# A two-layer graph network on one core: slot one-hots and prefix scan in four pieces, and the logit bias written into PSUM by ScalarE

## What was changed

Five things change in the passes.

- The bias matmul goes. ScalarE copies the float32 row `b_edge` into the bank of tile `kk + 2` at the head of its step `kk` (`seed`), when VectorE has read that bank's last tile; TensorE then accumulates onto it, and waits for `seeded` where it waited for `logit_ready`.
- `slots`, one operation over 32 tiles in step 19, becomes four of 8 tiles in steps 21, 23, 25 and 26.
- `scan`, one operation in step 12, becomes four in steps 12 to 15; `mask` becomes two; what follows moves by two steps.
- `place` moves from steps 21 and 29 to 9 and 13.
- The second and third normalisation of the node block move by one step on VectorE, and ScalarE's two square roots of one step are parted over steps 21 and 23.

The set-up loses the making of `b_parts` and gains four matmuls that open the banks.

```diff
@@ TensorE
                     if kk % 2 == 0:
-                        pe.wait_ge(o["logit_ready"], p * TILES + (kk - EB + 2 + LOG0))
+                        pe.wait_ge(o["seeded"], p * TILES + (kk + 2))
                     y = banks[kk % EB][:, 0:D + 2]
                     f0 = kk % (2 * EB)
-                    mm(y, feats[:, f0 * P:(f0 + 1) * P], w_edge[:], start=True, stop=False)
-                    mm(y, ones_bf[:], b_parts[:], start=False, stop=True).then_inc(o["y_ready"], 1)
+                    mm(y, feats[:, f0 * P:(f0 + 1) * P], w_edge[:], start=False, stop=True, skip_group_check=True
+                       ).then_inc(o["y_ready"], 1)
...
-                            pe.wait_ge(o["slot_ready"], w + 1)
+                            pe.wait_ge(o["slot_ready"], w * 4 + 4)
...
+                for b in range(EB):
+                    ins = mm(banks[b][:, 0:D + 2], ones[:], w_edge[:], start=True, stop=True)
+                ins.then_inc(o["primed"], 1)
                 n = count_of(pe)
@@ ScalarE
+                AHEAD = 2
+                def seed(p, kk):
+                    act.wait_ge(o["logit_ready"], p * TILES + (kk - EB + 1 + LOG0))
+                    s.copy(banks[kk % EB][:, 0:D + 2], b_edge[:]).then_inc(o["seeded"], 1)
...
-                node = {4: take_s, 6: deviation(0), 10: take_h0, 12: layer(0), 15: layer(1), 18: layer(2), 22: deviation(1, 2),
+                node = {4: take_s, 6: deviation(0), 10: take_h0, 12: layer(0), 15: layer(1), 18: layer(2), 21: deviation(1), 23: deviation(2),
                         28: take_x1, 31: take_p}
                 def body(p):
                     for kk in range(TILES):
+                        seed(p, kk + AHEAD)
                         if kk in (8, 16):
...
+                act.wait_ge(o["primed"], 1)
+                for kk in range(AHEAD):
+                    seed(0, kk)
@@ VectorE
-                def scan(p):
-                    wait_alone(dve, (o["tri_kept"], p + 1))
-                    flat = "p b t -> p (b t)"
-                    v.tensor_tensor_scan(upto[:].rearrange(flat), keep[:].rearrange(flat), hf[:].rearrange(flat), 0.0, ALU.mult,
-                                         ALU.add).then_inc(o["scanned"], 1)
...
+                SCANS = tuple(NB * U * n // 4 for n in range(5))
+                def scan(p, n):
+                    if n == 0:
+                        wait_alone(dve, (o["tri_kept"], p + 1))
+                    flat, piece = "p b t -> p (b t)", slice(SCANS[n], SCANS[n + 1])
+                    v.tensor_tensor_scan(upto[:, piece, :].rearrange(flat), keep[:, piece, :].rearrange(flat), hf[:, piece, :].rearrange(flat),
+                                         0.0, ALU.mult, ALU.add).then_inc(o["scanned"], 1)
...
-                def slots(p):
-                    wait_alone(dve, (o["ranked"], p * 2 + 2), (o["sorted"], p * U + U))
-                    v.tensor_tensor(in_pairs(slot[:]), pairs_over(one_up[:], TILES), over_pairs(rank_two[:], P), ALU.is_equal
-                                    ).then_inc(o["slot_ready"], 1)
+                SLOT_TILES = TILES // 4
+                def slots(p, n):
+                    if n == 0:
+                        wait_alone(dve, (o["ranked"], p * 2 + 2), (o["sorted"], p * U + U))
+                    tiles = slice(n * SLOT_TILES, (n + 1) * SLOT_TILES)
+                    v.tensor_tensor(in_pairs(slot[:, tiles, :]), pairs_over(one_up[:], SLOT_TILES), over_pairs(rank_two[:, tiles, :], P),
+                                    ALU.is_equal).then_inc(o["slot_ready"], 1)
...
-                node = {5: add_x, 6: first_norm, 11: residual(0), 14: residual(1), 17: residual(2), 20: out_sum, 21: out_norm, 23: last_norm,
+                node = {5: add_x, 6: first_norm, 11: residual(0), 14: residual(1), 17: residual(2), 20: out_sum, 22: out_norm, 24: last_norm,
                         30: table}
...
-                        if kk in (21, 29):
-                            place(p, (21, 29).index(kk), e)
+                        if kk in (9, 13):
+                            place(p, (9, 13).index(kk), e)
...
-                        if kk == 12:
-                            scan(p)
-                        if kk == 13:
-                            mask(p)
-                        if kk in (15, 16):
-                            fold_blocks(p, kk - 15)
-                        if kk == 17:
+                        if 12 <= kk < 16:
+                            scan(p, kk - 12)
+                        if kk in (14, 16):
+                            mask(p, kk // 2 - 7)
+                        if kk in (17, 18):
+                            fold_blocks(p, kk - 17)
+                        if kk == 19:
                             rank_of(p)
-                        if kk == 18:
+                        if kk == 20:
                             rank_pairs(p)
-                        if kk == 19:
-                            slots(p)
+                        if kk in (21, 23, 25, 26):
+                            slots(p, (21, 23, 25, 26).index(kk))
```

More of the change, by code:

```diff
@@ L456, in build @@
             w_edge = sb("w_edge", [P, D + 2], F32, ctx)
-            b_parts = sb("b_parts", [P, D + 2], BF16, ctx)
+            b_edge = sb("b_edge", [P, D + 2], F32, ctx)
             row = {n: sb(f"row_{n}", [P, D], F32, ctx)[:] for n in
@@ L520, in build @@
                 "slot_ready", "tagged_ready", "sorted", "rows_ready", "at_ready", "summed", "hot_ready",
-                "picked_ready", "tot_ready", "base_ready", "rel_ready", "go_ready", "keys_ready", "folded", "packed", "turned", "parts_ready")}
+                "picked_ready", "tot_ready", "base_ready", "rel_ready", "go_ready", "keys_ready", "folded", "packed", "turned", "parts_ready", "seeded", "primed")}
             rows_out = sem("rows_out", ctx)
@@ L865, in _ @@
                 flat = "p t n -> p (t n)"
-                junk, part_f = hot[0][:].rearrange(flat)[:, 0:D], hot[0][:].rearrange(flat)[:, 0:D + 2]
-                b_edge = hot[1][:].rearrange(flat)[:, 0:D + 2]
-                part_bf = unused[:, 0, :]
+                junk = hot[0][:].rearrange(flat)[:, 0:D]
                 link(v.memset(tab[:], 1.0))
@@ L896, in _ @@
                     link(v.tensor_scalar(t[:, D + 1:D + 2], t[:, D:D + 1], -1.0, None, ALU.mult))
[L898 to L904, removed]
                 v.memset(rstd[:], 0.0).then_inc(consts, 1)
@@ L923, in totals, with mask @@
                     v.tensor_tensor(fold[:, :, 0:wide], low, high, ALU.add).then_inc(o["folded" if n < 2 else "tot_ready"], 1)
-                def scan(p):
-                    wait_alone(dve, (o["tri_kept"], p + 1))
-                    flat = "p b t -> p (b t)"
-                    v.tensor_tensor_scan(upto[:].rearrange(flat), keep[:].rearrange(flat), hf[:].rearrange(flat), 0.0, ALU.mult,
-                                         ALU.add).then_inc(o["scanned"], 1)
-                def mask(p):
-                    wait_alone(dve, (o["scanned"], p + 1))
-                    v.tensor_tensor(upto[:, :, 1:L + 1], upto[:, :, 1:L + 1], hf[:, :, 1:L + 1], ALU.mult).then_inc(o["masked"], 1)
+                SCANS = tuple(NB * U * n // 4 for n in range(5))
[5 more added lines that the diff above has]
+                                         0.0, ALU.mult, ALU.add).then_inc(o["scanned"], 1)
+                def mask(p, n):
+                    wait_alone(dve, (o["scanned"], p * 4 + (n * 2 + 2)))
+                    piece = slice(SCANS[n * 2], SCANS[n * 2 + 2])
+                    v.tensor_tensor(upto[:, piece, 1:L + 1], upto[:, piece, 1:L + 1], hf[:, piece, 1:L + 1], ALU.mult
+                                    ).then_inc(o["masked"], 1)
                 HALF_NB = NB - NB // 2
@@ L939, in fold_blocks @@
                 def fold_blocks(p, n):
-                    wait_alone(dve, (o["masked"], p * 3 + n + 1))
+                    wait_alone(dve, (o["masked"], p * 4 + n + 2))
                     lo, many, hi = (U * m for m in FOLDS[n])
@@ L945, in rank_of @@
                 def rank_of(p):
-                    wait_alone(dve, (o["masked"], p * 3 + 3))
+                    wait_alone(dve, (o["masked"], p * 4 + 4))
                     with nc.allow_low_precision(reason="one whole number; those over 128 only have to stay over it"):
@@ L1153, in _ @@
                 dve.sem_inc(o["summed"], SUM0)
-                dve.sem_inc(o["slot_ready"], 1)
+                dve.sem_inc(o["slot_ready"], 4)
                 dve.sem_inc(nx["s"], 1)
```

## What the kernel has to compute

```python
edge_index = jnp.stack([src, dst])
x = _layernorm(x + layer0(x, edge_attr_64, src, dst, ...))
x = _layernorm(x + layer1(x, edge_attr_128, edge_index, ...))

def layer0(nodes, edges, senders, receivers, ...):
    messages = concatenate([nodes[senders], edges], -1) @ W_message
    agg = segment_sum(messages, receivers, num_segments=n)
    h = layer_norm(relu(agg) + nodes) * scale + bias
    return layer_norm(nodes + relu_mlp_skip(h, W0, W1, W2, ...)) * scale + bias

def layer1(node_features, edge_features, edge_index, ...):
    h = lrelu(node_features @ w_W + w_b)
    edge_h = lrelu(edge_features @ ew_W + ew_b)
    tgt, nbr = edge_index
    e_ij = concatenate([h[tgt], h[nbr], edge_h], -1) @ a_W + a_b
    alpha = softmax of e_ij over the edges with the same tgt
    return lrelu(segment_sum(alpha * h[nbr], tgt))
```

## The kernel as it stood

| | |
|---|---|
| time, median of three runs | 5584.84 us (5572.29 to 5585.05) |
| time of the profiled execution | 5568.53 us |
| span of the profile | 5566.7 us |
| busy over the span: TensorE, VectorE, GpSimd, ScalarE | 76%, 71%, 69%, 29% |
| busy in 1000 us inside the 51 passes: TensorE, VectorE, GpSimd, ScalarE | 875.92, 769.70, 740.75, 201.94 us |
| mean granted TensorE clock there | 0.97 of full speed |
| busy in 2200 us of the stage behind: TensorE, VectorE, GpSimd, ScalarE | 1504.95, 1420.50, 1633.96, 965.16 us |

### Its profile

One profiled execution on the slowest core, in us unless ns is written; L12 is line 12 of the kernel. 1 busy time (PEld: TensorE's weight loads), 2 busy tenths in 40 slices (PEclk: granted clock), 3 DMA queues, 4 the chain that ended last, 5 costly groups with the idle time before them and its releaser, 6 DMA issues. The chain is left out here.

```text
span 5566.7 us, 97068 instructions
## 1 busy us (share of the span) xinstructions
PE 4212.8 (76%) x20840; PEld 3053.4 (55%) x20841; DVE 3943.9 (71%) x12260; ACT 1623.8 (29%) x4443; POOL 3859.2 (69%) x3679
## 2 busy tenths in 40 slices
PE   5488888989888888989888556777667677666662
PEld 3366666656666666656666345555555555554551
DVE  8777777777777787777778556666666666666665
ACT  0021212112121211212121124444444444444444
POOL 0377777777777777777677257777777777777773
PEclk9799999999999999999999778888888888889886
DMA  1355555555555555555555444444444444444442
GB/s 41 94 150 149 152 139 152 142 150 145 147 145 145 150 142 147 146 151 146 140 149 141 58 136 104 104 105 105 105 105 106 105 106 105 106 105 104 105 106 73
DMA packets 573021, 682.69 MB, mean 123 GB/s; under 512 B 368278, under 2 KB 404462, under 8 KB 572732
## 3 DMA queue, kind: packets, MB, share of 16 engines
q0 software_dynamic: 175296, 472.19, 33.0%
q1 hardware_dynamic: 382716, 196.39, 13.3%
q10 hardware_dynamic: 14976, 13.69, 0.7%
HBM read 653.36 MB, written 27.66 MB: 122 GB/s over the span
## 5 line engine op out<-in xcount | busy, mean ns | idle before, releaser
L608 POOL DMA_INDIRECT rows<-in_x,picked x1785 | 2040.9, 1143 | 571.0 <-issue 527.1
L1450 POOL DMA_INDIRECT nbr<-nodetab,nbr_idx x1760 | 1666.5, 947 | 585.0 <-issue 515.9
L641 PE MATMUL bank<-w_edge,feats 128*128 128x258 f32 x3264 | 1023.1, 398 | 355.3 <-DVE unused L997 291.1
L1480 PE MATMUL bank<-nbr,w 128*128 128x258 f32 x3520 | 1119.7, 473 | 184.5 <-ACT w L1526 183.9
L656 PE MATMUL bank<-rows,hot 128*128 128x320 f32 x3570 | 1243.5, 448 | 10.1 <-DMA rows<-in_x,picked 7.4
L1480 PEld LDWEIGHTS bank<-nbr,w 128*128 128x128 f32 x3520 | 768.7, 229 | 417.1 <-ACT w L1526 290.8
L1512 ACT ACTIVATE w<-off,logit 128x128 f32<-128x128 bf16 x1760 | 562.1, 390 | 1189.0 <-DVE logit L1565 1132.7
L641 PEld LDWEIGHTS bank<-w_edge,feats 128*128 128x128 f32 x3264 | 560.7, 195 | 583.8 <-DVE unused L997 374.6
L997 DVE SCALAR_TENSOR_TENSOR unused<-bank,a_relu 128x258 bf16<-128x258 f32 x1632 | 684.8, 423 | 271.3 <-PE bank L642 247.6
L656 PEld LDWEIGHTS bank<-rows,hot 128*128 128x128 f32 x3570 | 590.5, 198 | 254.6 <-issue 38.9
L1471 PE MATMUL bank<-ident,w 128*128 128x128 f32 x1760 | 308.8, 302 | 525.0 <-ACT w L1512 524.1
(11 more groups left out here) (316 smaller groups left out, 4968.8 us busy)
## 6 DMA issues: line engine op xcount, KB each, us to landing
feats<-in_edge SPq DMA_DIRECT2D x408, 256.0 KB, 3.3
rows<-in_edge SPq DMA_DIRECT2D x255, 128.0 KB, 3.0
rows<-in_x,picked POOLq DMA_INDIRECT x1785, 3.4
nbr<-nodetab,nbr_idx POOLq DMA_INDIRECT x1760, 2.8
rows<-in_edge SPq DMA_DIRECT2D x153, 160.0 KB, 3.4
nbr_idx<-nbr_all SPq DMA_DIRECT2D x440, 2.0 KB
nodetab<-tab ACTq DMA_DIRECT2D x52, 129.0 KB
x_blk<-in_x SPq DMA_DIRECT2D x52, 128.0 KB
```

What stands on the lines that cost most here:

```text
L608: pool.indirect_dma_start(out=rows[:, STARTS[j] + s, 0:D], out_offset=None, in_=a["x"], in_offset=bass.IndirectOffsetOnAxis(ap=picked[j][: ...
L641: mm(y, feats[:, f0 * P:(f0 + 1) * P], w_edge[:], start=True, stop=False)
L1450: pool.indirect_dma_start(out=nbr[:, u * GC + k, :], out_offset=None, in_=nodetab, in_offset=bass.IndirectOffsetOnAxis(ap=nbr_idx[u][:, k: ...
L1480: ins = mm(O_PS[u % 2][:, 0:HW], w[:, u * GC + k, :], nbr[:, u * GC + k, :], start=(k == 0), stop=(k == GC - 1))
```

## On the chip

The edit cost 0.7% of the run time.

The change makes the kernel a little slower: 5617.02 us against 5576.41 us, medians of eight runs each, a ratio of 1.007 (95% interval 1.0059 to 1.0081), some 41 us or 0.8 us in each of the 51 passes. The forecast was 5442 us.

The account below looks back on a forecast made before the run. GpSimd was taken to stop TensorE's possible 8.8 us a pass at 56.9 - 52.6 = 4.3 us; about two thirds, 2.8 us, over 51 passes gave 5585 - 143, about 5442 us, range 5370 to 5560 us.

Parts of the forecast that it names:

- What the bias matmul was worth: On TensorE in the passes: removing the bias matmul, 155.5 us in 1000 us, could give up to 8.8 us a pass.
- The bound by GpSimd: In each pass: GpSimd without waits needs about 52.6 us of 56.9, so the gain stops at 4.3 us.
- The added link: ScalarE's copy between VectorE's read and TensorE's next tile: about 0.37 us a tile, some 12 us a pass, mostly idle engine.
- The way to the other side: ScalarE's copies queue behind other work, above all two 1.57 us casts: 1.5 us a pass lost, 5662 us; slower, chance 0.15.

Follow-up runs that it names:

- both repairs: The changed kernel with seeds three tiles ahead, not two, and 30 extra matmuls on TensorE in step 26: 5488.31 us, ratio 0.9838 to the kernel before.

## Afterwards

### Why the prediction was wrong

**The main cause.** Writing the bias row by ScalarE cost more than the bias matmul had. With the matmul back and all other parts of the change kept the kernel took 0.9948 of the time before; with neither matmul nor seed 0.9824; with the seed 1.007. So the matmul was worth 1.2% of the time, the seed costs 2.5%, and the pieces and moves on VectorE bring 0.5%: -0.52 - 1.24 + 2.46 = +0.70%. (Each part is the difference of two of these kernels, so the three add up to the change by construction.) The seed's price lies at two places of a pass, which is 32 steps of one tile each. In step 8 a seed stands in ScalarE's program order behind a square root and two casts (3.04 us), and VectorE waits 1.85 us for its bank, where it waits 0.3 us without any bias. In step 26 two seeds stand behind a square root that waits 4.76 us for VectorE's variance; TensorE is idle for 3.4 us, its granted clock is then 0.50 for 5.6 us, and VectorE waits 2.2 us at tiles 28 and 30. With 30 idle matmuls in that gap the clock stayed at 1.00 and the time fell from 1.007 to 0.993; with the seeds written one tile earlier it fell to 0.988, for which the clock behind the gap also rose to 0.70 or more in 13 of 18 passes; with both to 0.984, which is within the interval of having no bias at all.

**What the bias matmul was worth: the first step that failed.** I took the busy time of its record, 155.5 us in 1000 us or 8.8 us a pass, for time that TensorE would get back, let GpSimd hold it at 4.3 us and took two thirds of that. The records overlap: from its start to that of the next matmul are 0.11 us at full clock and 0.22 at half, so 32 of them occupy 3.5 us a pass at full clock (32 x 0.11), and of these the kernel could use 1.5 us: it took 5558 us with the matmul, and 5483 us with neither matmul nor seed, 75 us less over 51 passes. (The rest may be lost in TensorE's own waits for VectorE; that was not shown.) The term was some six times too large. In the sum as it stood, a gain of 4.3 us a pass less 1.5 for the copies, both parts failed: without any bias, with the pieces and moves, the kernel gained 5586 - 5483 = 103 us or 2.0 us a pass, and the copies then cost 2.46% or 2.7 us a pass. TensorE's busy time shows it as well: it went from 875.92 / 17.6 = 49.9 to 850.87 / 17.2 = 49.4 us a pass only, while its other matmuls took longer at the lower clock (the records of the edge matmuls 419 ns each and not 397). The Trainium skill says in "Perfetto Trace Analysis", section "Identifying the Most-Contended Engine", that the busy share of matmuls is a poor measure of how near a kernel is to its limit, because pipelined instructions look smaller in the trace. This trace agrees that it misleads, but not in the direction: here a record of 0.27 us stands for 0.11 us between starts, so it looks larger.

**The bound by GpSimd: right as a sum, and without effect.** GpSimd's pass without waits was put at 52.6 us, as what stops the gain. No run came down to it: the fastest, without any bias, takes 1000 x 32 / 582 = 55.0 us a pass. Nor did the bound stay where it was: with the pieces and moves on VectorE the gathers went from 1141 to 1020 ns (1031 with the bias by matmul and the rest kept), so the changed kernel's GpSimd would need (1000 - 148.2) / 17.2 = 49.5 us. The waits of its writes fell from 70.0 to 0.6 us, but it then waited 148.2 us for indices from VectorE. GpSimd was not what held these kernels.

**The added link: seen, and priced too low.** I counted the copy as about 0.37 us a tile on an idle engine (it took 376 ns) and let the link take a third of a gain. A copy cut to two columns brought the time from 1.007 to 0.992, so its length did matter, but hardly as a sum over tiles: the wait in step 8 stayed at 1.63 us, and what changed was the clock behind the stall of step 26, which was full in six of 18 passes and mostly 0.70 in the others, and not 0.50 in all.

**The way to the other side was in part the right one.** The prediction named ScalarE's program order and the two casts as the strongest way to a slower kernel, at 1.5 us a pass and 5662 us. The order and the casts are what makes the wait in step 8, and the kernel became slower by 0.8 us a pass; the other half of the way, the clock, the prediction did not name. Its chance was put at 0.15, beside a gain that was thought to be 2.8 us a pass and measured 2.0 without the copies.

**Not in the sum at all: the clock.** The kernel before already paid for a half clock: behind its stall of 2.56 us in step 26 the clock was 0.70 over 5.6 us in 12 of 18 passes, with VectorE waiting 1.16 and 1.38 us in the one looked at. Those passes lasted 57.2 us or more, and 55.5 where the clock behind the same stall was full. The pieces and moves shortened that stall to 2.08 us, and the clock was low behind it in six of 17 passes; this goes with the gain of 0.5%, in spite of pieces that take longer in sum (four scans 4.1 us for 3.62, four one-hots 2.7 us for 2.29). The seeds then made the stall 3.42 us, with the clock at 0.50 behind it in every pass. The Trainium skill, "TensorE: Matmul & The Clock Gate", section "What's actually happening", has the clock low by default and released by activity; the traces agree, with 0.50 and 1.00 as the levels on the two sides of a gap.

**What stays open.** At the turn of the loop TensorE is idle for 3.91 us, with a table load of 1.28 us that now stands ahead of the seeds, and its clock is low after it as well (0.50 from 1548 to 1550 us). With both repairs this stall was still 3.61 us and the time was that of no bias within the interval, so it seems to cost little here; that was not measured by itself. Nor does a stall's length alone tell whether the clock falls: after 2.56 us in the kernel before it fell in 12 of 18 passes, after 3.0 us in the run without a bias in four of 18. What decides it from pass to pass stays open. And the 30 matmuls were tried only in kernels with seeds, so what they would give the kernel before is not known.

### What to carry to other kernels

Price a matmul by the distance from its start to the next one's, not by the length of its record, and then only as far as the engine that waits for it can use it. Before work goes to an idle engine in the middle of a loop between two busy ones, look through that engine's program order for operations that wait for the same loop: each can become a wait of the whole loop. Writing one tile further ahead (one number here, 1.9% between the two kernels) may do most of it, but the work written ahead then holds back what stands behind it: here a copy that TensorE waits 1.22 us for. When TensorE has a gap, look at the granted clock behind the gap too: the gap may cost little because another engine is the slower one there, and the half clock after it may still cost.

### What the runs showed of the hardware that was not expected

More work made the kernel faster: 30 matmuls that serve nothing, 2.64 us in each of 51 passes, took 1.4% off the time, because the granted clock stayed at 1.00 behind the gap and not at 0.50. And a stall of one length, 2.56 us, was followed by a mean clock of 0.70 in 12 passes of the kernel before and of 1.00 in six.

The 30 matmuls write to columns of a bank that nothing else uses, while the node sums are being added up in its other columns; with them the output has a relative error of 0.48, so sums under way must have changed. The Trainium skill's "PSUM — Partial Sum Buffer", section "The four PSUM rules", says that two groups open at once in the same bank and quadrant of partitions can't both begin with the clearing flag, since the second clears the first's state. That fits what was seen, though the runs don't show the mechanism.
